# Feed-forward of a three-part block: expert result rows scattered to token order, then loaded plainly

**Trace summary.** How to read it: one execution, slowest core, us unless ns; L and a number is a source line. 1 busy time by engine, 2 the same in 40 slices (tenths; PEclk the granted TensorE clock), 3 DMA queues, 4 the chain that set the end, 5 groups by cost and what they waited for, 6 DMA issues and landing times. The chain is left out here.

```text
span 1949.3 us, 37105 instructions
## 1 busy us (share of the span) xinstructions
PE 1701.2 (87%) x10900; PEld 1425.3 (73%) x10900; DVE 1273.1 (65%) x3676; ACT 917.0 (47%) x3071; POOL 940.4 (48%) x2141
## 2 busy tenths in 40 slices
PE   2889879996559999999999999999999987789990
PEld 1666668774447888888878888888888876687770
DVE  4777844223877878878879888888878852342222
ACT  2777731233435556555555555465464532211330
POOL 1666625103475567557557556655745742115006
PEclk9999969997769999999999999999999998879995
DMA  9300001232110211211111111121121111302234
GB/s 323 137 0 0 1 1 68 84 109 90 39 32 20 44 36 32 55 26 40 47 30 40 44 36 44 32 45 36 34 52 26 40 46 22 136 14 98 89 98 130
DMA packets 153897, 110.86 MB, mean 57 GB/s; under 512 B 109809, under 2 KB 139633, under 8 KB 152945
## 3 DMA queue, kind: packets, MB, share of 16 engines
q1 hardware_dynamic: 147568, 91.88, 17.0%
q0 software_dynamic: 6144, 16.79, 2.7%
HBM read 79.52 MB, written 34.21 MB: 58 GB/s over the span
## 5 line engine op out<-in xcount | busy, mean ns | idle before, releaser
L1331 DVE SCALAR_TENSOR_TENSOR arena<-bank,convw,arena 128x255 f32<-128x255 f32 (+2 forms) x768 | 328.0, 476 | 12.0 <-ACT arena L1321 2.9
L1307 PE MATMUL bank<-xT,big 128*128 128x256 f32 x1024 | 245.0, 384 | 3.8 <-issue 2.2
L1591 POOL TENSOR_TENSOR arena<-arena 128x126 f32<-128x126 f32 (+22 forms) x496 | 178.4, 360 | 81.0 <-DMA arena<-in_eye 45.7
L1307 PEld LDWEIGHTS bank<-xT,big 128*128 128x128 f32 x1024 | 189.7, 192 | 27.2 <-issue 2.6
L1593 POOL TENSOR_TENSOR arena<-arena 128x126 f32<-128x126 f32 (+22 forms) x496 | 185.4, 374 | 38.9
L1321 ACT ACTIVATE arena<-bank,convw 128x256 f32<-128x256 f32 x256 | 105.7, 468 | 164.0 <-PE bank L1307 163.9
L1120 POOL DMA_INDIRECT arena<-ys_rows,posi x64 | 61.1, 955 | 247.0 <-DMA ys_rows<-arena 228.1
L719 POOL TENSOR_TENSOR arena<-arena,rsums 128x512 f32<-128x512 f32 x128 | 130.9, 1044 | 90.3 <-DVE rsums L546 90.3
L1737 POOL TENSOR_TENSOR arena<-arena,small 128x1024 f32<-128x1024 f32 x32 | 60.9, 1904 | 209.8 <-DVE small L1729 208.7
L660 ACT ACTIVATE arena<-bank,negmax 128x256 f32<-128x256 f32 x256 | 118.0, 473 | 54.2 <-DVE negmax L540 53.5
L1473 PE MATMUL bank<-big,xT 128*128 128x256 f32 x512 | 127.8, 393 | 0.0
(11 more groups left out here) (313 smaller groups left out, 4302.8 us busy)
## 6 DMA issues: line engine op xcount, KB each, us to landing
wout<-in_wout SPq DMA_DIRECT2D x32, 512.0 KB, 4.2
arena<-xs_rows SPq DMA_DIRECT2D x26, 384.0 KB, 3.5
ys_rows<-arena SPq DMA_DIRECT2D x78, 128.0 KB, 1.7
arena<-u_blocks SPq DMA_DIRECT2D x32, 256.0 KB, 3.9
xs_rows<-in_zero SPq DMA_DIRECT2D x1, 4992.0 KB, 37.2
arena<-in_wde SPq DMA_DIRECT2D x2, 2048.0 KB, 17.6
big<-in_wqkv SPq DMA_DIRECT2D x1, 4096.0 KB, 18.5
u_blocks<-arena SPq DMA_DIRECT2D x128, 32.0 KB, 1.7
```

Source lines behind the costliest of these rows:

```text
L1307: ins = nc.tensor.matmul(b[:, j, :], wqkv[:, k, w0 + j * P:w0 + (j + 1) * P], xT2[:, par, k, :], start=(k == 0), stop=(k == KD - 1))
L1331: ins = nc.vector.scalar_tensor_tensor(y[:, j, back:], b[:, j, 0:T - back], convw[:, 2 * p + s, 2 * e + j, TAPS - 1 - back:TAPS - back], y ...
L1591: psteps.link(nc.gpsimd.tensor_tensor(t, Yb[:, 0:nt, k:k + 1].to_broadcast([P, nt, w]), Ub[:, k, k + 1:].unsqueeze(1).to_broadcast([P, nt, ...
```

**Old kernel.**

- time, median of 3 runs: 1952.59 us (1950.76 to 1954.79)
- profiled execution: 1951.3 us, span 1949.3 us
- TensorE (PE) busy: 1701.2 us, 87% of the span
- VectorE (DVE) busy: 1273.1 us, 65%
- ScalarE (ACT) busy: 917.0 us, 47%
- GpSimd (POOL) busy: 940.4 us, 48%
- 64 gathers, both layers (L1120): 61.1 us busy, 247.0 us idle before them
- 64 scatters, both layers (L1114): 62.2 us busy, 102.6 us idle before them

**Task.**

```python
# x: 8 x 256 tokens of 256, f32
x = x + attention(layernorm(x))
x = x + ffn(layernorm(x))          # layer 0
x = x + gated_delta(layernorm(x))
x = x + ffn(layernorm(x))          # layer 1, same weights

def ffn(x):                        # E = 8 experts, K = 2 of them for each token
    probs = softmax(x @ gate_w.T)
    weights, indices = top_k(probs, 2)
    weights = weights / weights.sum(-1, keepdims=True)
    combine = sum_k weights[k] * one_hot(indices[k], 8)
    h = silu(x @ w_gate[e]) * (x @ w_up[e])          # 256 -> 176, for every e
    out = sum_e combine[:, e] * (h_e @ w_down[e])    # 176 -> 256
    sh = silu(x @ shw_gate) * (x @ shw_up) @ shw_down
    return out + sigmoid(x @ shgate_w) * sh
```

**Change tried.** Each normalised row carries a 257th column: the row of `ys_rows` (in token order, two choices side by side) to which its result is to go. The scatters to `xs_rows` send it along. As the number differs by choice, the 16 scatters of choice 0 go first, GpSimd waits until they have landed, rewrites the column, and sends the 16 of choice 1. When three slots are loaded, VectorE turns their column into integers with four operations; a row that no token filled in this layer gets a spare row behind the others. GpSimd then sends each slot's result to its destinations with one indirect DMA, in place of SyncE's plain store. When all of these have landed, SyncE loads the results in token order with eight plain loads of 512 KB, in place of the 32 gathers. The rows of `xs`, `xna` and `xs_rows` grow to 257 elements, and one constant (`ids`) is loaded at the start.

```diff
@@ -99,6 +99,9 @@
         iota, octal = rtc[:, NTILE + E * E:NTILE + E * E + 40], rtc[:, NTILE + E * E + 40:]
         wt = sb("wt", [P, NTILE, 4])
         posi, tei = sb("posi", [P, 2, NTILE], I32), sb("tei", [P, 5], I32)
+        dsti = sb("dsti", [P, NSLOT], I32)
+        ids = sb("ids", [P, NTILE + NSLOT])
...
@@ -270,8 +274,9 @@
         XT_BANK = 7
 
         ACC = 4
-        xs_dram = nc.dram_tensor("xs_rows", (NSLOT * P, D), F32).ap()
-        ys_dram = nc.dram_tensor("ys_rows", (NSLOT * P, D), F32).ap()
+        xs_dram = nc.dram_tensor("xs_rows", (NSLOT * P, D + 1), F32).ap()
+        NROW = 2 * NTILE * P
+        ys_dram = nc.dram_tensor("ys_rows", (1 + NROW + NSLOT * P, D), F32).ap()
         u_dram = nc.dram_tensor("u_blocks", (4, 4, P // SB, SB, SB), F32).ap()
         y_dram = nc.dram_tensor("y_blocks", (4, 4, P // SB, SB, SB), F32).ap()
 
...
@@ -1009,6 +1014,27 @@
             at_least(dve, ed_ps, n + j - 1)
             nc.vector.tensor_copy(ehT[:, j % 2, :, :], half(HT[j % 2]))\
                 .then_inc(ht_done, 1)
+
+        def row_ids_pool(pool, rep, c):
+
+            nc.gpsimd.tensor_scalar(xna[:, :, D:D + 1], ids[:, 0:NTILE].unsqueeze(2), float(NROW * rep + c), None, ALU.add).then_inc(id_done, 1)
+            pool.wait_ge(id_done, 2 * rep + c + 1)
+
+        def slot_rows_dve(dve, steps, rep, m):
+
+            dve.wait_ge(xs_in[m % 3], 16 * (loads_before(rep, m) + 1))
+            rid = xs[:, 3 * (m % 3):3 * (m % 3) + 3, D]
+            spare = ids[:, NTILE + 3 * m:NTILE + 3 * m + 3]
+            steps.link(nc.vector.scalar_tensor_tensor(dtmp[:, 0, :], rid, float(-NROW * rep), spare, ALU.add, ALU.subtract))
+            steps.link(nc.vector.scalar_tensor_tensor(dtmp[:, 1, :], rid, float(NROW * rep), dtmp[:, 0, :], ALU.is_gt, ALU.mult))
+            steps.link(nc.vector.tensor_tensor(dtmp[:, 0, :], dtmp[:, 1, :], spare, ALU.add))
+            nc.vector.tensor_scalar(dsti[:, 3 * m:3 * m + 3], dtmp[:, 0, :], 0.0, None, ALU.add).then_inc(dst_done, 1)
+
+        def slot_rows_out_pool(pool, rep, j):
+            pool.wait_ge(ys_sb, NSLOT * rep + j + 1)
+            pool.wait_ge(dst_done, LOADS * rep + j // 3 + 1)
+            nc.gpsimd.indirect_dma_start(ys_dram[:, :], bass.IndirectOffsetOnAxis(dsti[:, j:j + 1], 0), ys[:, j % 4, :], None)\
+                .then_inc(ys_out[j % 4], 16)
 
...
@@ -1082,6 +1108,8 @@
             for s in range(NSLOT + 1):
                 if s < NSLOT:
                     slot_mul_dve(dve, rep, s)
+                if s < NSLOT and s % 3 == 0:
+                    slot_rows_dve(dve, steps, rep, s // 3)
                 if s >= 1:
                     slot_hid_dve(dve, rep, s - 1)
 
@@ -1109,34 +1137,33 @@
             pool.wait_ge(pos_done, rep + 1)
             pool.wait_ge(xn_dve, NBATCH * (rep + 1))
             pool.wait_ge(xn_act, NBATCH * (rep + 1))
-            for i in range(NTILE):
-                for c in range(2):
+            for c in range(2):
+                if c:
+                    pool.wait_ge(xs_out, 16 * NTILE * (2 * rep + 1))
+                row_ids_pool(pool, rep, c)
+                for i in range(NTILE):
                     nc.gpsimd.indirect_dma_start(xs_dram[:, :], bass.IndirectOffsetOnAxis(posi[:, c, i:i + 1], 0), xna[:, i, :], None)\
                         .then_inc(xs_out, 16)
-            for a in range(4):
-                pool.wait_ge(ys_out[a], 16 * stores_before(rep + 1, a))
-            for i in range(NTILE):
-                for c in range(2):
-                    nc.gpsimd.indirect_dma_start(yg[:, i, c, :], None, ys_dram[:, :], bass.IndirectOffsetOnAxis(posi[:, c, i:i + 1], 0))\
-                        .then_inc(yg_in[i // 2], 16)
+            for j in range(NSLOT):
+                slot_rows_out_pool(pool, rep, j)
 
         def ffn_layer_sp(sp, rep):
             rows = xs_dram.rearrange("(j p) d -> p j d", p=P)
-            outs = ys_dram.rearrange("(j p) d -> p j d", p=P)
+            back = ys_dram[1:1 + NROW, :].rearrange("(i p c) d -> p i c d", p=P, c=2)
             sp.wait_ge(xs_out, 16 * 2 * NTILE * (rep + 1))
-            for m in range(LOADS + 2):
-                if m < LOADS:
-                    if m >= 3 or rep:
-                        sp.wait_ge(xst_ps, NSLOT * rep + max(3 * m - 6, 0))
-                    sp.dma_start(xs[:, 3 * (m % 3):3 * (m % 3) + 3, :], rows[:, 3 * m:3 * m + 3, :]).then_inc(xs_in[m % 3], 16)
-                if m >= 2:
-                    for j in range(3 * m - 6, 3 * m - 3):
-                        sp.wait_ge(ys_sb, NSLOT * rep + j + 1)
-                        sp.dma_start(outs[:, j, :], ys[:, j % 4, :]).then_inc(ys_out[j % 4], 16)
+            for m in range(LOADS):
+                if m >= 3 or rep:
+                    sp.wait_ge(xst_ps, NSLOT * rep + max(3 * m - 6, 0))
+                    sp.wait_ge(dst_done, LOADS * rep + max(m - 2, 0))
+                sp.dma_start(xs[:, 3 * (m % 3):3 * (m % 3) + 3, :], rows[:, 3 * m:3 * m + 3, :]).then_inc(xs_in[m % 3], 16)
+            for a in range(4):
+                sp.wait_ge(ys_out[a], 16 * stores_before(rep + 1, a))
+            for b in range(NBATCH):
+                sp.dma_start(yg[:, 2 * b:2 * b + 2, :, :], back[:, 2 * b:2 * b + 2, :, :]).then_inc(yg_in[b], 16)
 
         def combine_dve(dve, steps, rep, b):
 
-            dve.wait_ge(yg_in[b], 64 * (rep + 1))
+            dve.wait_ge(yg_in[b], 16 * (rep + 1))
             dve.wait_ge(sx_done, NBATCH * rep + b + 1)
             for c in range(2):
                 for t in range(TT):
...
@@ -2267,9 +2294,11 @@
     e, j = np.arange(E), np.arange(40)
     row = np.concatenate([P * np.arange(NTILE), (e[None, :] < e[:, None]).reshape(-1), j, 8 ** (j % 8)])
     rtc = np.ascontiguousarray(np.broadcast_to(row.astype(np.float32), (P, len(row))))
+    spare = 1 + 2 * NTILE * P + P * np.arange(NSLOT)[None, :] + p[:, None]
+    ids = np.concatenate([1 + 2 * (P * np.arange(NTILE)[None, :] + p[:, None]), spare], 1).astype(np.float32)
     qmask = SM_SCALE * (p[:, None] // HD % 2 == np.arange(2)[None, :]).astype(np.float32)
     return {"ident": np.eye(P, dtype=np.float32), "qmask": qmask.astype(np.float32), "upto": upto, "eye": eye, "pick": pick, "desc": desc,
-            "rtc": rtc, "zero": np.zeros((P, D), np.float32)}
+            "rtc": rtc, "ids": ids, "zero": np.zeros((P, D + 1), np.float32)}
 
 
```

More of the change, by code:

```diff
@@ L101, in build @@
         posi, tei = sb("posi", [P, 2, NTILE], I32), sb("tei", [P, 5], I32)
+        dsti = sb("dsti", [P, NSLOT], I32)
+        ids = sb("ids", [P, NTILE + NSLOT])
+        dtmp = sb("dtmp", [P, 2, 3])
         parts = sb("parts", [P, TT, 96], BF16)
@@ L163, in build @@
         xsT = view(carve(4 * P), "p (a k n) -> p a k n", a=2, k=KD)
-        xs = view(carve(9 * D), "p (a n) -> p a n", a=9)
+        xs = view(carve(9 * (D + 1)), "p (a n) -> p a n", a=9)
         ys_shared = carve(4 * D)
@@ L177, in build @@
         used["arena"] = 19600
[L178 to L181, removed]
+        xna_xTa = carve(NTILE * (2 * D + 1))
+        xna = view(xna_xTa[:, 0:NTILE * (D + 1)], "p (i n) -> p i n", i=NTILE)
+        xTa = view(xna_xTa[:, NTILE * (D + 1):], "p (k n) -> p k n", k=KD)
+        yg = view(xna_xTa[:, 0:2 * NTILE * D], "p (i c n) -> p i c n", i=NTILE, c=2)
         ones = carve(P)
@@ L241, in build @@
         xs_out, xs_zero = sem("xs_out"), sem("xs_zero")
+        id_done, dst_done = sem("id_done"), sem("dst_done")
         xs_in, ys_out = [sem(f"xs_in{n}") for n in range(3)], [sem(f"ys_out{n}") for n in range(4)]
@@ L768, in apply_dve @@
         def apply_dve(dve, b):
-            nc.vector.tensor_scalar(xna[:, 2 * b, :], x[:, 2 * b, :], mu[:, 2 * b, 0:1], rs[:, 2 * b, 0:1],
+            nc.vector.tensor_scalar(xna[:, 2 * b, 0:D], x[:, 2 * b, :], mu[:, 2 * b, 0:1], rs[:, 2 * b, 0:1],
                                     ALU.subtract, ALU.mult).then_inc(xn_dve, 1)
         def apply_act(act, b):
-            nc.scalar.activation(xna[:, 2 * b + 1, :], x[:, 2 * b + 1, :], ACT.Identity, bias=nmr[:, 2 * b + 1, 0:1],
+            nc.scalar.activation(xna[:, 2 * b + 1, 0:D], x[:, 2 * b + 1, :], ACT.Identity, bias=nmr[:, 2 * b + 1, 0:1],
                                  scale=rs[:, 2 * b + 1, 0:1]).then_inc(xn_act, 1)
@@ L2166, in _ @@
             for name, dst in (("ident", ident[:, :]), ("upto", upto[:, :]), ("pick", pick[:, :]),
-                              ("desc", desc[:, :, :]), ("qmask", qmask[:, :]), ("normw", normw[:, :]), ("rtc", rtc[:, :]), ("A_log", negA[:, :]), ("dt_bias", dtb[:, :])):
+                              ("desc", desc[:, :, :]), ("qmask", qmask[:, :]), ("normw", normw[:, :]), ("rtc", rtc[:, :]), ("ids", ids[:, :]), ("A_log", negA[:, :]), ("dt_bias", dtb[:, :])):
                 sp.dma_start(dst, io[name]).then_inc(c_in, 16)
@@ L2173, in _ @@
                 sp.dma_start(dst, io[name]).then_inc(w_ffn, 16)
```

(8 more changed lines are left out.)

**Forecast.** GpSimd's serial gather issues were taken to bound the second layer's end: 3.4 + 15.9 + 7.9 + 1.8 = 29.0 us against 49.9, 21 us saved. Predicted 1932 us, 8 times in 10 between 1924 and 1941 us.

**After the run.** The edit saved 1.5% of the run time.

The changed kernel takes 1923.02 us (1922.2 to 1923.92, 4 runs) against 1953.34 us (1950.76 to 1954.79): 30.3 us less, a ratio of 0.9846 with a 95% interval of 0.9835 to 0.9858.

What follows compares the result with a forecast made beforehand.

Steps and rivals of the forecast that it cites:

- the gathers were serial and nothing ran beside them: End of layer 1: 32 gathers about 1.26 us apart bind it, TensorE idle; 49.9 us from last slot's store to span's end.
- The scatters hide in the slot loop: Slot loop: 39 scatters of about 1.26 us issue each fit beneath TensorE's about 2.5 us a slot.
- The feared loss: Slot loop: VectorE's added operations delay the copy TensorE awaits by 1 us in each of 26 groups, giving 1957.6 us.
- The allowance of 1 us: Slot loop: VectorE's four small operations per three slots, in a loop it does not bound, cost 1 us in all.
- the forecast's 3.4 us: Behind layer 1's last slot: one scatter remains, about 1.0 us of issue and 2.4 us to land.
- the sum of the new end: End of layer 1 after the change: scatter, loads, stores and last combine add to 29.0 us, against 49.9 us before.
- 15.9 us for the loads' bytes: End of layer 1: eight plain loads, 4096 KB, at the rate of weights of 2816 KB landing in 10.9 us.
- 7.9 us for the stores' bytes: End of layer 1: eight result stores, 2048 KB, queue behind the loads at the same rate, adding up to 7.9 us.
- 1.8 us for the last combine: End of layer 1: the last combine adds 1.8 us to the loads and stores.
- no gain was counted in layer 0: End of layer 0: the next stage needs batch 0 alone, one load replaces four gathers; no gain counted.

**Why the forecast had the direction right and the gain too small.**

**The main cause: the gathers were serial and nothing ran beside them.** At the end of layer 1 the kernel before issued 32 gathers of 128 KB, one each 1.26 us (0.95 us of GpSimd and 0.30 us between them), from 1901.98 to 1941.24 us, while VectorE waited 3.2 to 3.6 us for each batch after the first and TensorE had ended. The changed kernel sends each slot's rows to token order from within the slot loop, and issues eight plain loads of 512 KB there in 4.2 us. From ScalarE's last copy to the end of the span that took 49.9 us before and 23.8 us after: 26.1 us. With nothing but the gathers replaced by plain loads, in both layers and with rows in the wrong order, the kernel took 1918.13 us, against 1953.93 us before and 1923.02 us for the whole change. The forecast named this cause, and it holds; whether it is the plain access, the size and number of the transfers or the issuing engine was not taken apart. The Trainium skill, "Perfetto Trace Analysis", section "DMA Instruction — SWDGE (GPSIMD)", says that the record of a GpSimd DMA ends when its descriptors are written, not when the data has landed. The trace agrees: a gather's record is 0.95 us long, and it lands 2.8 us after its issue. "DMA: Bandwidth & Descriptors" in the Trainium skill, section "SWDGE vs HWDGE vs iDMA", calls the issue from SyncE faster to set up and less flexible than that from GpSimd. Here SyncE took 0.36 to 0.63 us to issue a load of 512 KB, and GpSimd 0.95 us to issue a gather of 128 KB.

**The scatters hide in the slot loop, as forecast.** The forecast held that GpSimd's scatter of a slot's result fits beneath TensorE's work on a slot. A slot takes TensorE 2.49 us, and GpSimd idles about 1.5 us between two scatters of 0.97 us. Layer 1's 39 slots took 100.2 us before and after. The feared loss, that VectorE's four added operations hold up a copy by 1 us in each group of three slots, did not come: the copy did move behind them, but it had that much slack, and layer 0's slots took 99.9 us both times. The allowance of 1 us for them was not needed. What the longer rows and the added constant cost at the start of the kernel is not settled: in the profiled runs it may be some 2 us, little more than two runs with the same start differ. For what remains behind the last slot, the forecast's 3.4 us came out (3.3 us measured), but by luck: it added 1.0 us of issue to 2.4 us of landing, which already counts from the issue's start, and did not see that the last scatter starts 0.7 us late, behind the one before it.

**The step that failed first: the sum of the new end.** The forecast added 15.9 us for the loads' bytes, 7.9 us for the stores' bytes behind them and 1.8 us for the last combine: 25.6 us after the last scatter's landing. Measured are 20.5 us: 4.0 us until VectorE starts, 13.8 us of its 32 operations in a row, and 2.8 us for the last store. The order was as forecast, loads first and stores behind them in the queue. Two things were wrong. The price of the bytes was too high: the DMA engines moved 372 GB/s of loads from 1903 to 1914 us and 382 GB/s, nearly all stores, from 1914 to 1918 us, where the forecast had taken 2816 KB in 10.9 us, about 265 GB/s, from one load with its delay counted in; so the loads took 13.4 us from the first issue to the last landing, and not 15.9. And the terms do not add: the stores' bytes moved while VectorE was still adding, and only 2.8 us lie behind it, where the forecast had put 7.9. That the forecast's first and last terms, 15.9 + 1.8 = 17.7 us, come out at VectorE's 4.0 + 13.8 = 17.8 us is luck, as 32 operations of 0.43 us each were not in its sum; in the kernel before they lay spread among the gathers, 1.8 us to a batch. It is they that set the end: with this combine done twice the kernel took 1937.61 us, 14.6 us more than the changed kernel, about the 13.8 us that 32 operations last. Had the bytes set the end, it would have grown by the last batch's 2 us. But the bytes alone would have ended only about 1 us sooner, by an estimate from the pace of the stores.

**The step that failed second: no gain was counted in layer 0.** The forecast put layer 0 at nothing, since the next stage, the delta stage, needs only the first batch. With the change in layer 0 alone the kernel took 1949.1 us against 1953.93 us, 4.8 us less (2.7 to 6.4 by its interval). The forecast saw that only the first batch of four gathers is awaited there, but not that one load is there sooner than four gathers: VectorE idles 9.0 us and not 11.0 ahead of the first combine. Nor did it see that the other 28 gathers kept GpSimd until 502.0 us, and the next stage's first work on GpSimd behind them; in the run with layer 0 alone that work came 31.3 us behind the first combine and not 33.3. (In the profiled run of the changed kernel it came 33.4 us behind, where TensorE's clock rose later, as told below.) Together these carry nearly the whole 4.8 us: with layer 0 alone changed, TensorE came from its first slot of layer 0 to the same projection of the delta stage in 235.3 us, against 239.9 us before.

**Together:** 26.1 us at the end and 4.8 us from layer 0 make 30.9 us, against 30.3 us measured (27.7 to 32.2 by its interval) and 21 us forecast. The 9 us between are, within that interval, the sum of the new end (5 us) and layer 0 (4.8 us).

**What to carry to other kernels.**

Price a chain of transfers by what is issued serially, then ask which engine's work comes to the fore once it is gone. Here the new end was not the sum of bytes and combine: it was the first load's landing, then VectorE's combine, the longer of the two that ran side by side, then the last store. Price bytes in a row from a row of transfers: eight loads here moved 372 GB/s, where the one load that the forecast took gave 265. Indirect DMAs can be free where an engine idles in a loop: 39 scatters left layer 1's 39 slots at 100.2 us, while 32 gathers behind the loop took some 43 us with nothing beside them. An engine that is held by a queue of issues in a stage that does not wait for them may be wanted at the start of the next one; here that was about half of layer 0's 4.8 us.

**What the runs showed of the hardware.**

TensorE's clock gave back part of the profiled run's gain at the start of the delta stage. In the kernel before, TensorE idled 16.7 us after layer 0's last slot, resumed at 475.88 us, and worked at a granted clock of 0.50 (1.2 GHz) from 476.0 to 483.0 us and of 1.00 (2.4 GHz) from 483.1 to 488.2 us. In the changed kernel it idled 14.5 us, 2.2 us less, resumed at 475.95 us after a later start, and the granted clock was still 0.50 from 483.1 to 488.2 us, and 1.00 only from 488.8 to 495.5 us. Sixteen projections that begin at 484.85 us there took 5.63 us, where they had taken 3.70 us. In the profiled run with the change in layer 0 alone TensorE also idled 2.2 to 2.3 us less, but the clock was 1.00 from 483.7 to 490.0 us, the projections took 3.70 us, and the lead was kept; so it was in the run with the combine doubled. So in one run of the changed kernel 1.9 us of a lead of 2.2 us went back to the clock; why it rose later there was not tried.
